# An embedding look-up with a CIN tower: index patterns made on chip, predicated picks, a first chunk of one block, and another order of loads and gathers

**Profiler page.** The page is one execution under the profiler, slowest core; times in us unless marked ns, Lnnn a source line. Parts: engine busy times, 40 slices in busy tenths (PEclk is TensorE's granted clock), DMA queues, the critical chain, the costliest instruction groups (busy, mean ns, idle before and its releaser), DMA issues.

```text
span 224.9 us, 3049 instructions; the slowest of 8 cores (218.0 to 224.9 us)
## 1 busy us (share of the span) xinstructions
PE 197.8 (88%) x908; PEld 152.7 (68%) x908; DVE 135.4 (60%) x417; ACT 117.2 (52%) x365; POOL 141.6 (63%) x147
## 2 busy tenths in 40 slices
PE   8560394879999999999999999999999999999996
PEld 7560384656667767677777777766766675887994
DVE  2400599638666656576775667677667668787001
ACT  2220581574547756666776656666364444875002
POOL 4878157034475976797797978877756666785000
PEclk9885587999999999999999999999999999999999
DMA  6999519100000000000000000000000000000000
GB/s 134 271 301 323 170 62 320 78 0 3 3 0 0 0 1 0 3 1 0 0 1 3 0 0 0 1 0 0 3 0 1 1 1 0 3 0 0 3 0 0
DMA packets 2838, 9.50 MB, mean 42 GB/s; under 512 B 1035, under 2 KB 1548, under 8 KB 2438
## 3 DMA queue, kind: packets, MB, share of 16 engines
q1 hardware_dynamic: 2054, 9.08, 13.2%
q0 software_dynamic: 480, 0.12, 0.4%
q10 hardware_dynamic: 288, 0.11, 0.2%
HBM read 9.31 MB, written 0.00 MB: 41 GB/s over the span
## 4 chain that ended last, share of the span: by engine, by line
PE 70%; DVE 10%; ACT 8%; another core or an unknown queue 6%; issue 4%; ACTq 0%; DVEq 0%
PE y_ps L823 13%; PE y_ps L815 13%; PE y_ps L820 13%; PE x_ps L792 10%; PE g_ps L832 5%; PE y_ps L928 4%; DVE acc L684 3%; PE g_ps L775 3%; ACT scaled L507 3%; DVE emb L601 3%; PE y_ps L722 2%; DVE products L639 2%; PE y_ps L767 2%; ACT x_exact L491 1%
## 5 line engine op out<-in xcount | busy, mean ns | idle before, releaser
L507 ACT ACTIVATE scaled<-y_ps,x_t 128x128 f32<-128x128 f32 x296 | 84.8, 371 | 59.8 <-PE y_ps L823 59.4
L684 DVE SCALAR_TENSOR_TENSOR acc<-y_ps,x_t,acc 128x128 f32<-128x128 f32 x296 | 83.8, 343 | 29.7 <-PE y_ps L823 29.7
L419 POOL TENSOR_TENSOR scaled<-scaled 128x512 f32<-128x512 f32 x58 | 74.5, 1285 | 36.2 <-ACT scaled L507 34.2
L815 PE MATMUL y_ps<-w_hi,x_hi 128*128 128x512 f32 (+1 forms) x160 | 71.5, 447 | 0.4 <-ACT x_hi L497 0.4
L823 PE MATMUL y_ps<-w_hi,x_lo 128*128 128x512 f32 (+1 forms) x160 | 62.6, 392 | 0.1
L820 PE MATMUL y_ps<-w_lo,x_hi 128*128 128x512 f32 (+1 forms) x160 | 62.3, 390 | 0.0
L815 PEld LDWEIGHTS y_ps<-w_hi,x_hi 128*128 128x128 f32 x160 | 30.1, 188 | 11.2 <-issue 2.2
L820 PEld LDWEIGHTS y_ps<-w_lo,x_hi 128*128 128x128 f32 x160 | 30.1, 188 | 9.3 <-issue 3.8
L823 PEld LDWEIGHTS y_ps<-w_hi,x_lo 128*128 128x128 f32 x160 | 30.0, 188 | 7.6 <-DVE x_lo L644 1.3
L792 PE MATMUL x_ps<-products,w_sb 117*128 117x512 f32 (+1 forms) x70 | 29.4, 513 | 0.7 <-DVE products L639 0.2
L379 POOL DMA_INDIRECT emb<-in_tbl,ids_sb x15 | 14.3, 956 | 6.3 <-issue 3.8
(11 more groups left out here) (104 smaller groups left out, 186.8 us busy)
## 6 DMA issues: line engine op xcount, KB each, us to landing
w_sb<-in_w SPq DMA_DIRECT2D x1, 2496.0 KB
g_sb<-in_w SPq DMA_DIRECT2D x1, 1280.0 KB
g_sb<-in_w SPq DMA_DIRECT2D x1, 1216.0 KB
wt_sb<-in_wt SPq DMA_DIRECT2D x1, 768.0 KB
w_sb<-in_tables SPq DMA_DIRECT2D x1, 576.0 KB
w_sb<-in_tables SPq DMA_DIRECT2D x1, 560.0 KB
w_sb<-in_tables SPq DMA_DIRECT2D x1, 512.0 KB
wt_sb<-in_wt SPq DMA_DIRECT2D x1, 512.0 KB
```

The source lines that it names most:

```text
L419: nc.gpsimd.tensor_tensor(total, total, scaled[:, k, n, :], ALU.add).then_inc(pool_step, 1)
L507: end = nc.scalar.activation(scaled[:, g % 2, i, m * H:(m + 1) * H], y_ps[:, (NBANK * g + n) % YRING, m * H:(m + 1) * H], ACT.Copy, scale= ...
L684: nc.vector.scalar_tensor_tensor(into, y, x, into, ALU.mult, ALU.add).then_inc(stepped, 1)
L815: mm(out, hi, w1_hi[:, cols], start=True, stop=False)
```

**Old kernel.**

- time, median of 3: 226.76 us (226.56 to 227.03)
- the profiled execution: 226.71 us
- its span on the slowest core, core 7: 224.9 us
- spans of cores 0 to 3 / 4 to 7: 218.0 to 219.8 us / 223.8 to 224.9 us
- PE, DVE, ACT, POOL busy: 88%, 60%, 52%, 63% of the span
- first matmul of the main loop, core 7: 50.32 us
- first four slices of 5.6 us, GB/s moved: 134, 271, 301, 323
- the tables' loads: 512, 576 and 560 KB

**Task.**

```python
e = stack([tbl_f[ids[:, f]] for f in range(39)], axis=1)       # 1024 x 39 x 16
def cin_layer(X0, Xi, W, b):                                   # W as 128 x 39 x Fi
    return einsum('hjk,bjd,bkd->bhd', W, X0, Xi) + b[None, :, None]
X1 = cin_layer(e, e, W0, b0); X2 = cin_layer(e, X1, W1, b1); X3 = cin_layer(e, X2, W2, b2)
z = concatenate([X1.sum(2), X2.sum(2), X3.sum(2)], axis=1)     # 1024 x 384
h = relu(concatenate([z, dense_ctx], 1) @ W_top1 + b_top1)
y = relu(h @ W_top2 + b_top2) @ W_top3
```

**Change tried.**

- The identity, the partition index and the place index are made by three iotas on GpSimd and no longer loaded.
- The tables are loaded alone at first; w0, w1 and the biases are issued when the tables have landed, the MLP's weights when the first X1 is there. w1 comes in four pieces, w2 in three.
- Four gathers are issued at once, and the other eleven when all look-ups are announced.
- One table of 1000 rows moves to the group of the larger ones; the look-ups fill 7 banks, the one-hots are made four on VectorE and two on ScalarE.
- The mask product and the sum over places become one predicated copy per place, 8 over four banks and 20 over the rest.
- The embeddings are split into a high and a low part before they are turned, on 78 partitions in all instead of 128; the turning is a matmul with a rounded identity, and VectorE and ScalarE copy half of the d each.
- The first chunk is one block, the last three. The second chunk's seven spreads and products are fitted into block 0.
- Two more banks of w1's low part and the folding of w0 move from GpSimd to VectorE.

```diff
+IN_A = 16
+FIELDS_A = [f for f in range(F) if ROWS_OF[f] == RA][:IN_A]
+FIELDS_B = [f for f in range(F) if ROWS_OF[f] == RA][IN_A:] + [f for f in range(F) if ROWS_OF[f] == RB]
...
+EARLY_GATHERS = 4
...
-GROUPS = [(f, min(f + GA, NA), VA) for f in range(0, NA, GA)] + \
-         [(f, min(f + GB, NS), VB) for f in range(NA, NS, GB)]
+LOOKS = [(y, f, f + GA, VA) for y, f in zip(range(4), range(0, NA, GA))] + \
+        [(y, f, min(f + GB, NS), VB) for y, f in zip((4, 5, 6), range(NA, NS, GB))]
...
+HOT_ACT = (1, 4)
+HOT_DVE = tuple(n for n in range(N_BC) if n not in HOT_ACT)
...
-RP = 64
+RX = 2 * F
...
-CHUNKS = ((0, 2), (2, 6), (6, 10), (10, 14), (14, 16))
+CHUNKS = ((0, 1), (1, 5), (5, 9), (9, 13), (13, 16))
...
-LAYS = ((0, 2), (2, 9), (9, 16))
-LAY_AT = {(1, 3): (1,), (2, 9): (2,)}
+LAYS = ((0, 5), (5, 12), (12, 16))
+LAY_AT = {(1, 5): (1,), (2, 9): (2,)}
...
-NBANK_DVE = 5
+NBANK_DVE = 7
+
+NBANK_LO_EARLY = 5
...
-SECOND = Plan({(0, 1): (2,), (0, 3): (3,), (0, 5): (4,), (0, 7): (5,), (0, 9): (6,), (1, 7): (LEFT,)},
-              {(0, 1): (2,), (0, 3): (3,), (0, 5): (4,), (0, 7): (5,), (0, 9): (6,)},
-              {(0, 2): (0,), (0, 3): (1,), (0, 5): (2,), (0, 7): (3,), (0, 9): (4,), (1, 1): (5,), (1, 3): (6,)},
-              (1, 4), (1, 5), (1, 7))
+SECOND = Plan({(0, 0): (2,), (0, 2): (3,), (0, 3): (4,), (0, 5): (5,), (0, 6): (6,), (0, 7): (LEFT,)},
+              {(0, 0): (2,), (0, 2): (3,), (0, 3): (4,), (0, 5): (5,), (0, 6): (6,)},
+              {(0, 1): (0,), (0, 2): (1,), (0, 3): (2,), (0, 4): (3,), (0, 5): (4,), (0, 7): (5,), (0, 8): (6,)},
+              (0, 8), (0, 8), (0, 9))
...
+
+            sp.wait_ge(tab_a_loaded[1], 16)
+            sp.dma_start(consts[:, :], a["consts"]).then_inc(consts_loaded, 16)
+            sp.wait_ge(tab_b_loaded, 16)
+            sp.dma_start(bias[:, 0:3 + C1 + C2], a["bias"]).then_inc(bias_loaded, 16)
+            sp.dma_start(b1_rows[:, :], bass.AP(a["b1"].tensor, 0, [[0, 128], [1, H]])).then_inc(bias_loaded, 16)
             sp.dma_start(w0a_sb[:, :, :], a["w0a"]).then_inc(w0_loaded, 16)
             sp.dma_start(w0b_sb[:, :, :], a["w0b"]).then_inc(w0_loaded, 16)
-            for k, cols in enumerate((slice(0, NBANK // 2 * N), slice(NBANK // 2 * N, F * H))):
+            for k, (n0, n1) in enumerate(W1_PIECES):
+                cols = slice(n0 * N, min(n1 * N, F * H))
                 sp.dma_start(w1_sb[:, cols], a["w1"][:, cols]).then_inc(w1_loaded[k], 16)
-            sp.dma_start(bias[:, 0:3 + C1 + C2], a["bias"]).then_inc(bias_loaded, 16)
-            sp.dma_start(b1_rows[:, :], bass.AP(a["b1"].tensor, 0, [[0, 128], [1, H]])).then_inc(bias_loaded, 16)
+
+            sp.wait_ge(x1_hi_made, 1)
             for dst, src in ((wt1_sb[:, :, :], a["wt1"]), (wt1d_sb[:, :], a["wt1d"]), (dense_sb[:, :], a["dense"]),
                              (wt2_sb[:, :, :], a["wt2"]), (wt3_sb[:, :], a["wt3"])):
                 sp.dma_start(dst, src).then_inc(late_loaded, 16)
...
+            sp.wait_ge(looked_up, len(LOOKS))
+            for k in range(W2_PIECES):
+                js = slice(F // W2_PIECES * k, F // W2_PIECES * (k + 1))
+                sp.wait_ge(late_loaded, 16 * (k + 5))
+                sp.dma_start(w2_sb[:, js, :], a["w2"][:, js, :]).then_inc(late_loaded, 16)
             sp.wait_ge(out_kept, 1)
             sp.dma_start(y_out, y_sb[:, :]).then_inc(out_stored, 16)
             sp.wait_ge(out_stored, 16)
 
...
+            nc.gpsimd.iota(part_index[:, :], [[0, 1]], base=0, channel_multiplier=1, allow_small_or_imprecise_dtypes=True).then_inc(index_made, 1)
+            nc.gpsimd.iota(v_index[:, :], [[1, VB]], base=0, channel_multiplier=0, allow_small_or_imprecise_dtypes=True).then_inc(index_made, 1)
+            nc.gpsimd.iota(off_diagonal[:, :], [[1, 128]], base=0, channel_multiplier=-1, allow_small_or_imprecise_dtypes=True).then_inc(index_made, 1)
 
             pool.wait_ge(ids_loaded, 16)
             for n in range(NS, F):
+                if n == NS + EARLY_GATHERS:
+
+                    pool.wait_ge(looked_up, len(LOOKS))
                 pool.indirect_dma_start(
...
                     in_offset=bass.IndirectOffsetOnAxis(ap=ids_sb[:, n:n + 1], axis=0),
                 ).then_inc(gathered[n >= LAST_GATHERS], 16)
 
 
-            pool.wait_ge(w0_loaded, 32)
-            nc.gpsimd.tensor_tensor(w0_sb[:, :, :], w0a_sb[:, :, :], w0b_sb[:, :, :], ALU.add).then_inc(w0_folded, 1)
+            pool.wait_ge(emb_hi_made, 3)
+            pool.wait_ge(gathered[1], 16 * (F - LAST_GATHERS))
+            nc.gpsimd.tensor_tensor(emb_x[:, F + LAST_GATHERS:, :], emb[:, LAST_GATHERS:F, :], emb_x[:, LAST_GATHERS:F, :].bitcast(fp32),
+                                    ALU.subtract).then_inc(emb_last_lo_made, 1)
...
-            act.wait_ge(consts_loaded, 16)
-            for n in range(1, N_BC, 2):
+            act.wait_ge(index_made, 3)
+            for i, n in enumerate(HOT_ACT):
...
+            act.wait_ge(place_copied, VA + 2 * VB)
+            nc.scalar.activation(emb_x[:, 0:NS, :], emb[:, 0:NS, :], ACT.Copy).then_inc(emb_hi_made, 1)
+            for k, (f0, f1) in enumerate(((NS, LAST_GATHERS), (LAST_GATHERS, F))):
+                act.wait_ge(gathered[k], 16 * (f1 - f0))
+                nc.scalar.activation(emb_x[:, f0:f1, :], emb[:, f0:f1, :], ACT.Copy).then_inc(emb_hi_made, 1)
...
-            act.wait_ge(x0_turned, TURN)
-            nc.scalar.activation(xs_db[0:64, :, 0:FIRST_BS], turned[0:64, :, 0:FIRST_BS], ACT.Copy).then_inc(x0_hi_made, 1)
+
+            def keep_lower_ds(k):
+                b0, b1 = PARTS_OF_X[k]
+                nc.scalar.activation(xs_db[:, 0:D // 2, b0:b1], turned[:, 0:D // 2, b0:b1], ACT.Copy).then_inc(lower_ds_kept, 1)
+
+            act.wait_ge(x0_turned, TURN // 2)
+            keep_lower_ds(0)
             keep_left(0)
-            act.wait_ge(x0_lo_made, 1)
-            nc.scalar.activation(xs_db[:, :, FIRST_BS:SECOND_BS], turned[:, :, FIRST_BS:SECOND_BS], ACT.Copy).then_inc(x0_hi_made, 1)
-            nc.scalar.activation(xs_db[:, :, SECOND_BS:], turned[:, :, SECOND_BS:], ACT.Copy).then_inc(x0_hi_made, 1)
-            nc.scalar.activation(exact_db[64:128, :, :], turned[64:128, :, SECOND_BS:], ACT.Copy).then_inc(x0_exact_kept, 1)
+            keep_lower_ds(1)
+            keep_lower_ds(2)
...
-            def make_one_hot(n):
-
-                if n % 2:
-                    return
+            for n in HOT_DVE:
                 dve.wait_ge(blocks_spread, n + 1)
                 nc.vector.tensor_scalar(one_hot[:, BC * n:BC * (n + 1), :],
-                                        bc_banks[n % 2].rearrange("p (f b) -> p f b", b=BT),
-                                        part_index, None, ALU.is_equal).then_inc(one_hot_made[0], 1)
-
-            def pick_rows(i):
-
-                f0, f1, v = GROUPS[i]
-                n = f1 - f0
-                pick = pick_a[:, f0:f1, :] if v == VA else pick_b[:, f0 - NA:f1 - NA, :]
...
-                nc.vector.tensor_tensor(picked[:, i % 2, 0:n * v * D].rearrange("b (p d) -> b p d", d=D),
-                                        blk_banks[i % len(blk_banks)][:, 0:n * v * D].rearrange("b (p d) -> b p d", d=D),
-                                        pick.rearrange("b f v -> b (f v)").unsqueeze(2).broadcast_to([BT, n * v, D]),
-                                        ALU.mult).then_inc(pick_taken, 1)
...
+                                        bc_banks[n].rearrange("p (f b) -> p f b", b=BT),
+                                        part_index[:, :], None, ALU.is_equal).then_inc(one_hot_made[0], 1)
+
...
+            def pick_place(p, banks, f0, f1, v, picks):
+
+                ys = banks.shape[1]
+                fs = (f1 - f0) // ys
+                rows = banks[:, :, 0:fs * v * D].rearrange("b y (f v d) -> b y f v d", v=v, d=D)
+                masks = picks.rearrange("b (y f) v -> b y f v", y=ys)[:, :, :, p]
+                into = emb[:, f0:f1, :].rearrange("b (y f) d -> b y f d", y=ys)
+                return nc.vector.copy_predicated(into, masks.unsqueeze(3).broadcast_to([BT, ys, fs, D]), rows[:, :, :, p, :])
...
-            for n in range(NBANK_DVE):
+            dve.wait_ge(looked_up, 4)
+            for p in range(VA):
+                if p > 0:
+                    dve.wait_ge(place_copied, p)
+                pick_place(p, y_ps[:, 0:4, :], 0, NA, VA, pick_a[:, :, :]).then_inc(place_copied, 1)
+            dve.wait_ge(w0_loaded, 32)
+            nc.vector.tensor_tensor(w0_sb[:, :, :], w0a_sb[:, :, :], w0b_sb[:, :, :], ALU.add).then_inc(w0_folded, 1)
+
+            def make_w1_lo(n):
                 cols = slice(n * N, min(n * N + N, F * H))
                 dve.wait_ge(w1_hi_made, n + 1)
                 nc.vector.tensor_tensor(w1_lo[:, cols], w1_sb[:, cols], w1_hi[:, cols].bitcast(fp32), ALU.subtract).then_inc(w1_lo_made, 1)
 
+            for n in range(NBANK_LO_EARLY):
+                make_w1_lo(n)
...
+            at = NA + 2 * GB
+            dve.wait_ge(looked_up, 6)
```

(171 more changed lines are left out.)

107 lines of the change are left out of this document (25 added, 82 removed).

**Effect.** Change in run time: -3.1%.

The changed kernel takes 219.81 us (218.84 to 220.53, 4 runs) where the kernel before took 226.66 us in the same runs: a ratio of 0.9688, 95% interval 0.9596 to 0.9779, 6.85 us less. The forecast was 216.3 us.

The account below looks back on a forecast made before the run. The prediction saw TensorE mostly waiting ahead of the loop and, from 50.1 us, busy all the time at full clock. It summed 226.8 - 6.5 - 5 + 1.5 to about 216 and predicted 216.3 us, 8 times in 10 between 212.0 and 221.5 us.

Parts of the forecast that it names:

- The loop behind its start stays as it is, since TensorE is busy all the time at full clock: Main loop: from 50.1 us TensorE is busy 21.9 of 21.9 us, so the 174.8 us behind should stay nearly unchanged.
- The second chunk in one block costs 1.5 us: Loop: the second chunk's seven products must fit into one block instead of two, giving back 1.5 us.
- With the tables alone at first, the wait of 13.94 us goes: Ahead of the transposes, slowest core: VectorE's 13.94 us behind an unknown queue, all loads outstanding, should mostly go.
- Transposes at 30.5 us: Ahead of the loop: look-ups announced at about 13 us, eleven gathers 13.6 us, transposes near 30.5 us, 6.5 us earlier.
- From the transposes to the loop 8 us instead of 13.1 us: Transposes to loop: single-pass transposes, no exact copy, no low pass and a narrower first chunk leave about 8 us, 5 less.
- The forecast's own three terms: Whole kernel: 6.5 us from earlier transposes, 5 us from the shorter way to the loop, 1.5 us given back in the loop.

**Why the direction was right and the sum was wrong.**

The main cause of the measured outcome is the new order in the loop: products, kept left sides and the split of X1 are issued ahead of an engine's next bank and no longer behind it. The prediction did not name it. With that alone the kernel took 220.74 us instead of 227.01 us, 6.3 us, where the whole change gave 6.85 us. All else together (loads, gathers, picks, turning, the first chunk) came, by this subtraction, to about half a microsecond, because gains and losses cancel there; the changed kernel with the old order was not run. In the profiled executions the blocks behind block 0 give 5.5 us of the 7.9 us by which the slowest core's span is shorter.

- **"The loop behind its start stays as it is, since TensorE is busy all the time at full clock": wrong.** Blocks 1 to 15 went from 146.5 us to 141.0 us. The forecast carried a stretch of 21.9 us over to all 174.8 us; that stretch holds blocks 0 and 1 alone, which the new order shortened by 0.2 us, while blocks 10 to 14 gave 4.4 us. And the busy share hid about half of the waits: TensorE read 154.98 us busy of 158.81 us in the loop before, 3.83 us idle, and 6.0 us could be taken. With the order alone the same matmuls read 151.75 us of 152.81 us. Their records, 0.39 to 0.45 us long at a distance of 0.23 us, cover short pauses. The chain of waits had it: 4.7% of the loop on VectorE's sums and 2.3% on its products. The Trainium skill's page "Perfetto Trace Analysis", section "Identifying the Most-Contended Engine", says that matmul busy time is not a good measure of how close TensorE is to its roofline; by that rule, this trace agrees. The reason that it gives, that pipelined instructions look smaller in a trace, is not what this trace shows: here the records are longer than their distance.
- **"The second chunk in one block costs 1.5 us": too small.** At full clock block 0 took 15.2 us instead of 12.3 us, 2.9 us. On the slowest core it took 17.7 us, because TensorE was granted half its clock until 48.1 us. With the first chunk of two blocks again, and all else as changed, the kernel took 215.87 us, 3.9 us less than the 219.81 us: the smaller chunk starts the loop 1.9 us earlier at full clock and pays more than that back.
- **"With the tables alone at first, the wait of 13.94 us goes": it went, for another reason.** With w0, w1 and the biases issued together with the tables the kernel took 218.91 us and the wait stayed away. With all 15 gathers issued at once it came back on one die, and the time was 223.61 us. It is the split into four and eleven gathers that removes it. Put into the kernel before alone, the split removed the wait too, but the kernel took 230.07 us, slower than before: there the last gather was issued at 29.55 us on one core and took 8.4 us to land. So the split pays only together with something else in the change. That it is the later load of w2 fits the traces (205 to 267 GB/s at the time of that landing, 8 GB/s and less in the changed kernel) and was not tested.
- **"Transposes at 30.5 us": they start at 31.3 to 35.1 us, on the slowest core at 33.2 us.** The eleven gathers came about 1.25 us apart, as forecast. On the slowest core the look-ups were mis-sized: they ended at 16.7 us and not at 13 us, and the low part of the last gathered embeddings was ready at 33.04 us, 0.15 us ahead of the transposes. On the other seven cores the look-ups ended at 12.4 to 14.7 us, and what came last had not been counted: VectorE splits the other embeddings only behind w1's low parts and the picks, and was done 0.3 to 1.5 us ahead of the transposes; the warm-up matmuls, which wait for w1's low part, filled that time. The warm-ups are not a plain loss: without them the transposes started 0.7 us earlier on average and the kernel took 219.63 us, the same, as every core then ran at half clock up to 40 us or longer. The page "TensorE: Matmul & The Clock Gate" of the Trainium skill, Part 1, says that the throttled state is the default and activity releases it; the trace agrees, with 0.50 granted in the 10.39 us behind a TensorE that had stood idle for 17.9 us.
- **"From the transposes to the loop 8 us instead of 13.1 us": right in size.** 7.35 us at full clock, 9.0 to 9.5 us on the four cores whose clock fell to half on the way.

That 219.8 us lay within the range is luck in good part. The forecast's own three terms (it summed 226.8 - 6.5 - 5 + 1.5 to about 216; it is 216.8) measured 3.8 and 3.9 us of gain and 5.4 us of loss on the slowest cores, 2.3 us in all where 10 us had been put. The 5.5 us of the loop, which were not forecast, made up for most of the rest.

**What to carry to other kernels.**

An engine that is shown busy all the time is no proof that the stage can't be shortened; follow the chain of waits through it, and where it leaves for another engine, see whether the awaited piece only stands behind something that nobody waits for yet. Issue what the busiest engine waits for ahead of the bulk work of its neighbours: here that took 6.3 us without removing an instruction. Starting a loop earlier with a smaller first piece moves that piece's work into the loop's first block, where it may cost more than the start gained, above all if the clock is still at half there.

**What the runs showed of the hardware that was not expected.**

- With 15 indirect gathers issued in a row, on the four cores of one die TensorE's semaphore updates came up to 15.7 us late: look-ups of one core that ended by their records at 9.3 to 11.5 us were announced together at 25.0 to 25.1 us. On the other die, in the same execution, they came at once. With four gathers and eleven after the look-ups, no look-up was late by more than 1.6 us on any core. On another chip it was the cores 0 to 3 and not 4 to 7. What holds the updates back was not found.
- Which cores fall to half the clock between the transposes and block 0 differs between executions of the same kernel. In the profiled one it was cores 1, 2, 5 and 6, and core 6 was the slowest with 217.0 us; in another, core 2 was, with 218.7 us and a mean clock of 0.938, while core 6 took 211.0 us at 0.976. The metric takes the slowest of eight.
